# One-hot rows of a graph layer: one broadcast compare becomes four compares with a scalar per partition

## The edit

The one-hot rows of a group were one `tensor_tensor` over 128x512 elements: node numbers 1 to 128 broadcast over four tiles, compared with the bf16 node number of each edge, broadcast over 128 columns. Now each tile has a `tensor_scalar` over 128x128 elements, whose scalar per partition is the fp32 word that holds the record's node number. For that the bf16 moves from the low to the high half of its word: `LO` goes from 60 to 61, and ACT's last copy of a record writes places 61 and 62 where it wrote 60 and 62. `hot_ready` is counted up once for each group, as before.

```diff
-    LO = K
+    LO = K + 1
     KR = K + 4
     DST = KR // 2 - 1
@@ ACT, records
-                nc.scalar.copy(to[:, :, KA + 2 * A:LO], from_ps[:, :, 0:A])
-                nc.scalar.copy(to[:, :, LO:KR:2], from_ps[:, :, KA:RC]).then_inc(staged, 1)
+                nc.scalar.copy(to[:, :, KA + 2 * A:K], from_ps[:, :, 0:A])
+                nc.scalar.copy(to[:, :, LO:LO + 2], from_ps[:, :, KA:RC]).then_inc(staged, 1)
@@ DVE, edge loop
-                    v.tensor_tensor(hot[:, u, :].rearrange("p (j n) -> p j n", n=P),
-                                    node_iota[:, :].unsqueeze(1).to_broadcast([P, G, P]),
-                                    rec_bf[:, r, :, LO:LO + 1].to_broadcast([P, G, P]), ALU.is_equal).then_inc(hot_ready, 1)
+                    for j in range(G):
+                        last = v.tensor_scalar(hot[:, u, j * P:(j + 1) * P], node_iota[:, :], rec[:, r, j, LO // 2:LO // 2 + 1], None,
+                                               ALU.is_equal)
+                    last.then_inc(hot_ready, 1)
```

## The program it belongs to

```python
z = concat([h[src], h[dst], edge_feat], axis=1)      # per edge
m = sigmoid(z @ gate_w + gate_b) * softplus(z @ cand_w + cand_b)
agg = segment_sum(m, src, num_segments=N)
agg_bn = (agg - mean(agg, 0)) * rsqrt(var(agg, 0) + eps) * gamma + beta
out = layernorm(h + softplus(h + agg_bn))
```

## The kernel as it stood

| what | value |
|---|---|
| time, median of 3 runs | 1686.52 us (1684.91 to 1689.63) |
| the profiled execution's own time | 1676.91 us |
| its span | 1675.2 us |
| busy PE / DVE / ACT / POOL | 1222.8 / 1276.3 / 1173.2 / 1112.3 us |
| chain that ended last, by engine | POOL 41%, issue 24%, PE 16%, DMA 9%, DVE 8% |
| idle of DVE before L884, 209 steps | 265.8 us |
| gathers L505, busy / idle before | 844.3 / 260.0 us |

### Its profile

One profiled execution on the slowest core, in us unless ns is written; L12 is line 12 of the kernel. 1 busy time (PEld: TensorE's weight loads), 2 busy tenths in 40 slices (PEclk: granted clock), 3 DMA queues, 4 the chain that ended last, 5 costly groups with the idle time before them and its releaser, 6 DMA issues.

```text
span 1675.2 us, 38167 instructions
## 1 busy us (share of the span) xinstructions
PE 1222.8 (73%) x9159; PEld 991.8 (59%) x9160; DVE 1276.3 (76%) x2729; ACT 1173.2 (70%) x2124; POOL 1112.3 (66%) x1078
## 2 busy tenths in 40 slices
PE   7685999996377777777777777777777777777520
PEld 7563666664156666666666666666666666666410
DVE  7878777777457777777777777777777777777587
ACT  4101666664268888888888888888888888888455
POOL 1401566557677777777777777777777777777345
PEclk9897999997589999999999999999999999999765
DMA  5661333331144444444444444444444444445702
GB/s 124 225 264 56 113 117 121 119 115 64 67 107 114 110 114 112 113 114 111 114 113 113 113 113 110 113 113 113 113 108 111 112 113 113 115 109 103 118 0 77
DMA packets 190948, 187.90 MB, mean 112 GB/s; under 512 B 128893, under 2 KB 149451, under 8 KB 190789
## 3 DMA queue, kind: packets, MB, share of 16 engines
q0 software_dynamic: 47808, 130.61, 28.0%
q1 hardware_dynamic: 135746, 40.80, 10.7%
q10 hardware_dynamic: 7360, 16.07, 2.6%
HBM read 140.89 MB, written 46.44 MB: 112 GB/s over the span
## 4 chain that ended last, share of the span: by engine, by line
POOL 41%; issue 24%; PE 16%; DMA 9%; DVE 8%; ACT 1%; POOLq 0%; ACTq 0%; DVEq 0%; SPq 0%
POOL work L505 40%; DMA records<-work,rows 4%; PE turn_ps L1082 4%; PE z_ps L1042 3%; DMA work<-dst_table,late 2%; PE z_ps L1075 2%; PE z_ps L1043 2%; DMA late<-records 2%; DVE work L730 1%; DMA gamma_row<-in_L_gnn_bn_beta_dram 1%; PE z_ps L1027 1%; POOL records L496 1%; DVE work L967 1%; POOL own_a L540 1%; DVE row_base L783 1%
## 5 line engine op out<-in xcount | busy, mean ns | idle before, releaser
L505 POOL DMA_INDIRECT work<-dst_table,late x836 | 844.3, 1010 | 260.0 <-issue 252.0
L636 ACT ACTIVATE work<-work 128x1024 f32<-128x1024 f32 x627 | 671.9, 1072 | 0.2
L884 DVE TENSOR_TENSOR work<-z_ps,work 128x768 f32<-128x768 f32 x209 | 200.2, 958 | 265.8 <-PE z_ps L1110 265.6
L1129 PE MATMUL z_ps<-own_a,work 128*128 x2508 | 388.9, 278 | 0.0
L1110 PE MATMUL z_ps<-work,ident 128*128 128x256 f32 x418 | 147.0, 434 | 281.7 <-DMA work<-dst_table,late 281.6
L1129 PEld LDWEIGHTS z_ps<-own_a,work 128*128 128x128 bf16 x2508 | 250.5, 100 | 31.2
L496 POOL DMA_INDIRECT records<-work,rows x160 | 190.1, 1188 | 112.0 <-DMA records<-work,rows 51.5
L902 DVE SCALAR_TENSOR_TENSOR work<-work 128x1024 f32<-128x1024 f32 x209 | 255.1, 1221 | 0.1
L1110 PEld LDWEIGHTS z_ps<-work,ident 128*128 128x128 f32 x418 | 62.6, 189 | 320.6 <-DMA work<-dst_table,late 320.6
L877 DVE TENSOR_TENSOR work<-work,sum_ps 128x128 f32 x836 | 235.5, 282 | 4.8 <-DVE work L877 4.8
L1127 PE MATMUL z_ps<-w_stack,late 128*128 128x256 bf16 x836 | 232.8, 278 | 0.0
(11 more groups left out here) (191 smaller groups left out, 1573.1 us busy)
## 6 DMA issues: line engine op xcount, KB each, us to landing
records<-late ACTq DMA_DIRECT2D x4, 3344.0 KB, 28.2
late<-records SPq DMA_DIRECT2D x209, 64.0 KB
work<-dst_table,late POOLq DMA_INDIRECT x836
dst_table<-own_a SPq DMA_DIRECT2D x49, 128.0 KB, 1.7
work<-delta_d SPq DMA_DIRECT2D x8, 500.0 KB, 5.1
work<-in_edge_attr_dram SPq DMA_DIRECT2D x1, 3500.0 KB
x_in<-in_x_dram SPq DMA_DIRECT2D x48, 64.0 KB, 2.0
out_dram<-work SPq DMA_DIRECT2D x6, 448.0 KB
```

The source lines that it names most:

```text
L505: pool.indirect_dma_start(out=dst_rows[:, r, j, :], out_offset=None, in_=dst_table, in_offset=bass.IndirectOffsetOnAxis(ap=rec[:, r, j, DS ...
L636: nc.scalar.activation(to[:, b, :], source[:, b, :], function, **scaling).then_inc(logs_ready, 1)
L884: v.tensor_tensor(z[:, b, 0:(G - 1) * D2], z_ps[:, b, 0:(G - 1) * D2], dst_rows[:, r, 0:G - 1, :].rearrange("p j d -> p (j d)"), ALU.add). ...
L1129: mm = pe.matmul(to, hot_t[:, b, j * P:(j + 1) * P], src_parts[:, bass.ds(at[j] * (3 * D2) + k * D2, D2)], start=False, stop=k == 2 and j ...
```

## Measured

New time over old: 1.0045, so close to no change.

| | before | after |
|---|---|---|
| median of 20 runs | 1686.97 us (1679.05 to 1695.72) | 1695.27 us (1686.85 to 1702.3) |
| ratio | | 1.0045, 95% interval 1.003 to 1.006 |
| span of the profiled execution | 1675.2 us | 1693.8 us |
| gathers L505, busy / idle before | 844.3 / 260.0 us | 861.7 / 258.7 us |

By the ratio the change costs about 7.6 us. The two profiled executions lie 18.6 us apart, since the one of before took 1676.91 us, less than any of the 20 timed runs of its kernel; so the two traces show more difference than the kernels have. L893 of before is L894 after, L902 is L903.

What follows compares the result with a forecast made beforehand. The prediction took POOL's four gathers a step to bound the edge loop, some waiting for DVE; a 0.20 us later release over 209 steps added 42 us, giving 1728 us, range 1672 to 1785, with mutual blocking possibly adding more.

Steps and rivals of the forecast that it cites:

- That POOL's gathers bound the loop, and not DVE: Edge loop: four gathers a step, 0.948 us each plus 0.30 us issue, make 4.99 of 5.26 us; DVE idles 1.27.
- The length of the four compares, 283 ns each and 0.80 us in all: On DVE in the edge loop: four 128-column compares hold DVE about 0.80 us, where the old compare held it 0.60.
- The sum, "209 x 0.20 = 42 us": Edge loop, 209 steps: L902 ends 0.20 us later and releases the last gather 0.20 us later, adding 42 us.
- The path that it wrote down for one step: Edge-loop step length: last gather landed, L1110, L884, one add, the compare, one add, L902, then a last gather of 0.95 us.
- That compares and gathers might lock each other out for 0.4 us a step: Edge loop: new compares on DVE and a POOL gather may block each other, adding up to some 0.4 us a step.
- That the stage of records keeps its time: Stage that makes records: its time stays the same, as L621 only moves its columns.
- The way to the other side: Edge loop: third gather slips between short compares, L902 stalls nothing, step falls towards 4.99 us, kernel about 1640 us; faster 0.22.

## Looking back

### Why the direction was right and the size wrong

The kernel became 0.45% slower, 1686.97 to 1695.27 us (ratio 1.0045, 1.003 to 1.006), and the prediction had 1728 us. The main cause of the slowdown is the one it named: the four short compares hold DVE for 0.79 us where the broadcast one held it for 0.60, so the scaled add behind them ends 0.2 us later, and a gather that waits for it goes on later. It is small because the same change took another wait away: in the two traces the waits of gathers for the compare fell from 30.2 to 5.0 us, and those for the scaled add grew from 23.4 to 65.6. The gathers lasted 861.7 us instead of 844.3, or instead of 849.0 in the kernel with the new record layout and the old compare, and the time they last explains the span in all eight kernels traced, within 5 us of 119.

- **That POOL's gathers bound the loop, and not DVE: right.** Gaps between gathers stayed at 0.30 us. (The two long gathers, of 1.20 and 1.03 us, stand in the earlier trace rows and not in the earlier trace rows.) Putting the scaled add ahead of the compares, with the same DVE work and more idle time of DVE before L884 (333.5 us against 240.9), cost 6.0% over the changed kernel: 1788.91 us.
- **The length of the four compares, 283 ns each and 0.80 us in all: right.** 282 ns at the median, about 0.79 us. That their length acts on the time was shown both ways. With constants in place of the per-partition scalars alone (so 0.23 us shorter) the kernel took 1668.56 us beside 1682.29 for the kernel before, less than that kernel. With each compare cut in two (0.52 us longer) it took 1729.83 us beside 1680.54. With the broadcast compare cut into four of its own kind it took 1694.97 us beside 1682.29, about as the whole change: the cut, and not the kind of compare, makes the difference.
- **The sum, "209 x 0.20 = 42 us": here the prediction failed.** It let the scaled add's end release the last gather of a group, so that each of the 209 steps paid the whole 0.20 us. The path that it wrote down for one step (last gather landed, L884, compare, scaled add, a last gather of 0.95 us) is by the medians before 5.64 + 0.95 = 6.59 us long, and a step takes 5.22, so it cannot lie within one step. Two things were wrong. First, the gather that waits for the add is the first of the next group, held by an add that follows the group end before; a shift of the add is shared by two steps and counts half. Making the compares 0.52 us longer moved the median step by 0.235 us, from 5.265 to 5.50, where half is 0.26; making them 0.23 us shorter moved it by 0.085, to 5.18, where half is 0.12. Second, the fourth gather had waited for the broadcast compare, and that wait also lay on the path: it was 30.2 us in all, and 5.0 after the change, because a gather gets in between short compares. The prediction saw both waits in the rows, but charged only the longer one's delay and credited nothing for the other. The compare's end had set a step of about 5.24 us, the later scaled add sets 5.26; the medians are 5.22 and 5.265, and 209 x 0.045 = 9 us against 7.6 measured. That this comes so close is in part luck: the mean steps of the two traces differ by some 0.08 us, twice as much as the medians, as some steps are far longer.
- **That compares and gathers might lock each other out for 0.4 us a step: they do, for under 0.1 us.** Gathers that start under the new compares wait 0.01 us at the median, 5.0 us in all, and then mostly to the end of the one compare they start under. The other way it shows more plainly: a compare that starts shortly before a gather's end is stretched until 0.05 us past it. Of the 125 new compares that start 0.25 to 0.45 us before a gather's end, 111 took over 40 ns more than the median; with four tensor_tensor of the same size in their place it was none of 112. The mean compare is 19 ns above the median, 0.08 us for four. The rule of the Trainium skill ("SBUF — State Buffer", section "Who interferes with whom") that a two-port tensor_scalar blocks GpSimd for its whole length, and is blocked by it where GpSimd was first, agrees at this scale, by one compare at a time, where the prediction allowed for 0.4 us a step. A whole row did hold gathers where eight tensor_scalar with a constant stood for the scaled add: they waited up to 1.06 us, and that kernel took 1734.69 us beside 1682.29. A row of eight compares did not. Why these differ stays open.
- **That the stage of records keeps its time: right.** The new record layout with the old compare ran at 0.9999 (0.9977 to 1.0021) of the kernel before, 1684.06 us.
- **The way to the other side, in which a gather slips in between short compares and the step falls towards 4.99 us: half of it.** The gather did slip in, but the one behind it met the add and waited for longer, 0.24 us at the median of the first of a group where it was 0.08. How much of the 830 us outside the gathers would give way without these waits was not tried.

### What to carry to other kernels

When GpSimd issues indirect DMAs that set the pace, look at every gather that lasts longer than the shortest, and at the DVE instruction it started under: the lengths beyond the floor add up to the loss, and the place of long DVE instructions against the gathers' starts counts more than DVE's load. But a single one of these waits need not be worth its length, since the next wait can take over what it frees. Find out by place in the group which gather waits for which instruction before a shift is summed over the steps; a wait that reaches over two periods counts half, and one that goes is to be credited. Add up the path that is said to set a step: where it is longer than the step, it reaches over more than one. Four instructions for one hold the engine longer, here by 0.2 us with 128 columns each, and a compare of half the columns saved only 32 of 282 ns.

### What the hardware showed beyond that

- A gather's start waits for a long DVE instruction with two SBUF inputs (up to 1.0 us under the scaled add), but not for L884, with one input in PSUM: of the 192 that started under it before, none waited more than 0.02 us.
- Instructions of 128 columns back to back, with one SBUF input or two, let a gather in between them: it waits at most 0.14 us, to the end of the one it starts under, but for a few. Eight tensor_scalar with a constant, back to back, held 63 of 65 gathers that started under the second to fourth of them until the eighth began; eight with a scalar per partition and 64 columns held none of 65.
- A tensor_scalar of 128 columns that starts 0.25 to 0.45 us before a gather's end is stretched, by up to 0.24 us, until 0.05 us past that end (111 of 125 compares); a tensor_tensor of the same size is not (0 of 112).
- A per-partition scalar makes a 128-column compare 60 ns longer than a constant (282 against 222 ns at the median).
- Halving a compare from 128 to 64 columns hardly shortens it: 278 ns mean against 302, both between 700 and 1300 us.
